# Queries of batches 3 to 7 transposed by DMA, and the row maxima split in the TensorE matmuls, in a gated cross-attention block

## What was changed

For batches 3 to 7 one transposing DMA from `q_nat` to `q_stack`, issued by SyncE in step b - 2 after the DMAs of the maxima, replaces TensorE's 16 transposes and the two copies. The scores of these batches wait for that DMA, and so does GpSimd before it writes the same half of `q_nat` again. VectorE only rounds the maxima to bf16 (`max_high`); TensorE forms the remainder, fp32 maximum times the identity plus `max_high` times minus the identity, in PSUM. A few instructions of the last step and the steps behind it change places, and the number of `keep_warm` matmuls changes.

```diff
-    WARM = (12, 4, 2)
+    WARM, WARM_FRONT = (12, 4), (2, 2, 6, 2)
-    WARM_MAX, WARM_MID, WARM_SLOTS = 3, 3, (1, 2)
+    WARM_MAX, WARM_TURN, WARM_MID, WARM_SLOTS = 3, 1, 3, (1, 2)
...
-                if p == Q_AT[k > 0] and k + 1 < B:
+                if p == Q_AT[k > 0] and k + 1 < Q_BY_PE:      # Q_BY_PE = 3
                     fills.append(("q", k + 1, 0))
...
+        def in_count(b):
+            return 16 * len(range(b, Q_BY_PE - 1, -2))
...
@@ sync
-                    for e in range(2):
-                        row = e * HALF_ROWS + STACK
-                        sp.dma_start(q_stack[row:row + MP, b, :],
-                                     max_T[e * MP * PG:(e + 1) * MP * PG, b % 2, :]).then_inc(max_out[b % 2], 16)
+                    for part in range(MP):
+                        row = STACK + part
+                        sp.dma_start(q_stack[row:row + HALF_ROWS + 1:HALF_ROWS, b, :],
+                                     max_T[part * 2 * PG:(part + 1) * 2 * PG, b % 2, :]).then_inc(max_out[b % 2], 16)
+                b = k + 2
+                if Q_BY_PE <= b < B:
+                    sp.wait_ge(q_split, 5 * b)
+                    sp.dma_start(q_stack[:, b, :].rearrange("p (h s) -> p h s", s=S), q_nat[:, b % 2].rearrange("s h c d -> s (h c d)"),
+                                 transpose=True).then_inc(q_in[b % 2], 16)
@@ gpsimd, split_q
-                    if b >= 2:
+                    if b >= Q_BY_PE + 2:
+                        pool.wait_ge(q_in[b % 2], in_count(b - 2))
+                    elif b >= 2:
                         pool.wait_ge(q_tr, 2 * (b - 1))
@@ scalar
-                    last = nc.scalar.activation(max_T[:, s, :], misc_b[0:2 * MP * PG, 0:S], ACT.Copy)
+                    last = nc.scalar.activation(max_T[:, s, :], misc[0:2 * MP * PG, 0:S], ACT.Copy)
...
+            act.wait_ge(const_done, 2)
+            nc.scalar.activation(minus_b[:], ident_b[:], ACT.Copy, scale=-1.0).then_inc(minus_done, 1)
             keys(0)
...
             exps(B - 2, 4)
+            exps(B - 2, 5)
             evacuate(("max", B - 1))
-            exps(B - 2, 5)
@@ vector: split_max(k, 0), split_max(k, 1) give way to high_max(k)
+            def high_max(b):
+                dve.wait_ge(a_free, PAIRS * (b + 1))
+                if b >= 2:
+                    dve.wait_ge(misc_full, turn_no[("max", b - 2)] + 1)
+                nc.vector.tensor_reduce(max_high[:, b % 2], neg_max[:, b % 2].unsqueeze(2), AX.X, ALU.max).then_inc(max_step, 1)
@@ vector, step 7: row_max(7, 3) and high_max(7) come ahead of
@@ move_weights, stats2_of(3, ...) and x_scales(2, 7)
@@ tensor, turn "max"
-                    if n < 2:
-                        keep_warm(7, WARM_MAX)
-                    pe.wait_ge(max_step, 2 * (n + 1))
-                    last = nc.tensor.transpose(misc_b[0:2 * MP * PG, 0:S], max_parts[:, s].rearrange("s e i g -> s (e i g)"), ident_b[:])
+                    if n < B - 1:
+                        keep_warm(7, WARM_MAX if n < 2 else WARM_TURN)
+                    if n == 0:
+                        pe.wait_ge(minus_done, 1)
+                    pe.wait_ge(a_free, PAIRS * (n + 1))
+                    nc.tensor.matmul(misc[2 * PG:4 * PG, 0:S], neg_max[:, s], ident[:], start=True, stop=False)
+                    pe.wait_ge(max_step, n + 1)
+                    nc.tensor.matmul(misc[2 * PG:4 * PG, 0:S], max_high[:, s], minus_b[:], start=False, stop=True)
+                    last = nc.tensor.matmul(misc[0:2 * PG, 0:S], max_high[:, s], ident_b[:], start=True, stop=True)
@@ tensor, scores_a
-                pe.wait_ge((q_low, q_high)[p // 2], b + 1)
+                if b < Q_BY_PE:
+                    pe.wait_ge((q_low, q_high)[p // 2], b + 1)
+                else:
+                    pe.wait_ge(q_in[b % 2], in_count(b))
...
+                    if (k, p) == (0, PAIRS - 1):
+                        keep_warm(6, 2)
...
                     if k == 0:
-                        keep_warm(6, WARM[2])
+                        keep_warm(6, WARM_FRONT[p])
```

More of the change, by code:

```diff
@@ L49, in build @@
     OFF = KV // 2
-    Q_AT = (PAIRS - 1, 1)
+    Q_AT, Q_BY_PE = (PAIRS - 1, 1), 3
     SLOTS = DOWN + B
@@ L109, in build @@
         neg_max = sb("neg_max", [P, 2, 2 * PG])
-        max_parts = sb("max_parts", [P, 2, 2, MP, PG], BF16)
+        max_high = sb("max_high", [P, 2, 2 * PG], BF16)
         max_T = sb("max_T", [2 * MP * PG, 2, S], BF16)
+        minus_b = sb("minus_b", [P, P], BF16)
         probs = sb("probs", [P, PRING, G * S])
@@ L166, in build @@
         ln1_step, ln1_pool = sem("ln1_step"), sem("ln1_pool")
+        q_in = [sem("q_in0"), sem("q_in1")]
         q_first, q_split, q_tr, q_low, q_high = sem("q_first"), sem("q_split"), sem("q_tr"), sem("q_low"), sem("q_high")
         misc_full, misc_free = sem("misc_full"), sem("misc_free")
+        minus_done = sem("minus_done")
         a_full, a_free, max_step, max_out = sem("a_full"), sem("a_free"), sem("max_step"), [sem("max_out0"), sem("max_out1")]
@@ L682, in _ @@
                             exps(*scores_at(k, u))
-                    if p == Q_AT[k > 0] and k + 1 < B:
+                    if p == Q_AT[k > 0] and k + 1 < Q_BY_PE:
                         queries(k + 1)
@@ L818, in row_max @@
                 if p == 0 and b >= 2:
-                    dve.wait_ge(max_step, 2 * (b - 1))
+                    dve.wait_ge(misc_full, turn_no[("max", b - 2)] + 1)
                 at = 2 * (fill_no["s", b, p] % 2)
@@ L1003, in _ @@
                     denominators(k - 3)
-                if 1 <= k and k + 1 < B:
+                if 1 <= k and k + 1 < Q_BY_PE:
                     queries(k + 1)
@@ L1013, in _ @@
                 x_scales(x_b, 6)
[L1014 to L1023, removed]
+                if k < B - 1:
+                    if x_batch(k - 4) is not None:
+                        stats2_of(x_batch(k - 4), 0)
+                    if pair and k:
+                        stats1_of(2 * pair + 1, 0)
+                    x_scales(x_b, 7)
+                    if x_batch(k - 4) is not None:
+                        stats2_of(x_batch(k - 4), 1)
+                    if pair and k:
+                        stats1_of(2 * pair + 1, 1)
+                if k < B - 1 and turns[k][6] and turns[k][6][0] == "w":
                     move_weights(turns[k][6][1])
                 row_max(k, 3)
+                if k == B - 1:
+                    move_weights(turns[k][6][1])
                 weights_step(k, 3)
-                split_max(k, 0)
-                split_max(k, 1)
+                high_max(k)
                 if k == 0:
@@ L1034, in _ @@
                 weights_step(k, 4)
+                if k == B - 1:
+                    stats2_of(3, 0)
+                    x_scales(2, 7)
+                    stats2_of(3, 1)
             for i in range(4):
@@ L1326, in _ @@
                     if k == 0:
-                        keep_warm(6, WARM[2])
+                        keep_warm(6, WARM_FRONT[p])
             scores_b(B - 2, 4)
+            scores_b(B - 2, 5)
             outputs(B - 3)
             turn_of(("max", B - 1))
-            scores_b(B - 2, 5)
             turn_of(("xq", 2))
```

## What the kernel has to compute

```python
q = layernorm(x)                               # x (8, 128, 256)
qh = q.reshape(B, S, KV, G, D).transpose(0, 2, 3, 1, 4)
kh = ctx.reshape(B, S, KV, D).transpose(0, 2, 1, 3); vh = kh
weights = softmax(einsum('bkgsd,bktd->bkgst', qh, kh) / sqrt(D))
x = x + tanh(g_xattn) * einsum('bkgst,bktd->bkgsd', weights, vh)   # heads merged
x = x + tanh(g_ffn) * ffn(layernorm(x))        # bit_linear: gate, value, out
```

## Where the time went without the edit

| | |
|---|---|
| time, median of 3 runs | 134.43 us (133.36 to 134.57) |
| the profiled execution's own time | 134.37 us |
| its span in the trace | 132.4 us |
| busy: PE, DVE, ACT, POOL | 115.4, 109.2, 91.0, 100.8 us |
| mean granted TensorE clock | 0.973 of full speed |
| chain that ended last, by engine | PE 42%, DVE 18%, ACT 15%, POOL 9%, issue 8%, DMA 4% |

### Profiler output for the unedited kernel

The page is one execution under the profiler, slowest core; times in us unless marked ns, Lnnn a source line. Parts: engine busy times, 40 slices in busy tenths (PEclk is TensorE's granted clock), DMA queues, the critical chain, the costliest instruction groups (busy, mean ns, idle before and its releaser), DMA issues.

```text
span 132.4 us, 3185 instructions
## 1 busy us (share of the span) xinstructions
PE 115.4 (87%) x1055; PEld 65.7 (50%) x1059; DVE 109.2 (82%) x260; ACT 91.0 (69%) x180; POOL 100.8 (76%) x173
## 2 busy tenths in 40 slices
PE   3988599799989989798996997989999999897881
PEld 3966487575454444453543353342335455453770
DVE  5988995768887869999799987796899897879951
ACT  3056516999889777876974767789599768967310
POOL 7328898989988994999849986788485899599600
PEclk9999959999999999999999679999999999999999
DMA  5669920000000000000000000000000001110112
GB/s 104 144 272 413 389 72 2 2 7 5 0 5 10 0 10 0 1 3 0 10 0 0 7 11 0 5 2 2 0 7 0 0 0 40 40 35 10 65 56 79
DMA packets 5241, 5.99 MB, mean 45 GB/s; under 512 B 2538, under 2 KB 4714, under 8 KB 4970
## 3 DMA queue, kind: packets, MB, share of 16 engines
q1 hardware_dynamic: 4042, 5.41, 11.7%
q10 hardware_dynamic: 1184, 0.39, 1.2%
HBM read 4.60 MB, written 1.05 MB: 43 GB/s over the span
## 4 chain that ended last, share of the span: by engine, by line
PE 42%; DVE 18%; ACT 15%; POOL 9%; issue 8%; DMA 4%; SPq 1%; ACTq 0%; POOLq 0%; DVEq 0%
PE ps L1252 8%; PE ps L1231 7%; DVE neg_max L821 6%; PE ps L1298 5%; ACT probs L590 5%; PE ps L1292 5%; PE ps L1214 4%; PE ps L1258 3%; DMA ctx_sb<-in_ctx 3%; PE ps L1190 2%; ACT q_stack L609 2%; ACT hqT L734 2%; PE ps L1202 2%; PE ps L1238 2%; PE ps L1269 2%
## 5 line engine op out<-in xcount | busy, mean ns | idle before, releaser
L821 DVE TENSOR_REDUCE neg_max<-ps 128x8 f32<-128x1024 f32 x32 | 38.8, 1216 | 7.1 <-PE ps L1202 7.0
L590 ACT ACTIVATE probs<-ps 128x512 f32<-128x512 f32 x64 | 35.7, 603 | 5.0 <-PE ps L1214 4.1
L1214 PE MATMUL ps<-q_stack,k_stack 50*128 50x512 bf16 x64 | 19.7, 392 | 3.0 <-ACT probs L590 1.5
L1298 PE MATMUL ps<-ones 128*128 128x128 f32 x106 | 17.8, 321 | 2.1 <-POOL ident_b L309 2.1
L1231 PE MATMUL ps<-probs,v_tiles 128*32 128x512 f32 x128 | 17.9, 632 | 0.0
L1298 PEld LDWEIGHTS ps<-ones 128*128 128x128 f32 x106 | 15.6, 227 | 3.2 <-POOL ident_b L309 2.1
L1252 PE MATMUL ps<-gvT,xqT 128*128 128x512 bf16 x60 | 16.5, 380 | 0.8 <-ACT gate L597 0.6
L1202 PEld LDWEIGHTS ps<-k_stack,q_stack 48*128 48x128 bf16 x256 | 9.1, 98 | 14.7 <-issue 13.7
L1202 PE MATMUL ps<-k_stack,q_stack 48*128 48x128 bf16 x256 | 14.4, 226 | 2.1 <-DVE neg_max L821 1.3
L917 DVE TENSOR_TENSOR w_sb<-gate,ps 128x512 f32<-128x512 f32 x16 | 10.8, 676 | 3.2 <-ACT gate L597 3.1
L734 ACT ACTIVATE hqT<-ps 128x512 bf16<-128x512 bf16 x15 | 8.2, 593 | 7.3 <-PE ps L1269 7.3
(11 more groups left out here) (129 smaller groups left out, 238.3 us busy)
## 6 DMA issues: line engine op xcount, KB each, us to landing
w_sb<-in_L_ffn_gate_w SPq DMA_DIRECT2D x1, 1024.0 KB, 9.5
w_sb<-in_L_ffn_val_w SPq DMA_DIRECT2D x1, 1024.0 KB, 12.5
w_sb<-in_L_ffn_out_w SPq DMA_DIRECT2D x1, 1024.0 KB, 11.8
out<-y SPq DMA_DIRECT2D x7, 128.0 KB, 1.7
x_sb<-in_x SPq DMA_DIRECT2D x1, 512.0 KB, 10.4
ctx_sb<-in_ctx ACTq DMA_DIRECT2D x1, 256.0 KB, 3.9
x_sb<-in_x SPq DMA_DIRECT2D x2, 128.0 KB, 3.2
x_sb<-in_x SPq DMA_DIRECT2D x1, 256.0 KB, 4.0
```

What stands on the lines that cost most here:

```text
L590: nc.scalar.activation(probs[:, n % PRING, :], ps[:, 4 + n % 2, :], ACT.Exp, scale=SCALE).then_inc(exp_done, 1)
L821: nc.vector.tensor_reduce(neg_max[:, b % 2, :].rearrange("s (e pg) -> s e pg", e=2)[:, :, p * G:(p + 1) * G], ps[:, at:at + 2, :].rearrang ...
L1214: nc.tensor.matmul(ps[:, 4 + n % 2, :], k_stack[row:row + ROWS, b, p, :], q_stack[row:row + ROWS, b, p * G * S:(p + 1) * G * S], start=Tru ...
L1298: nc.tensor.matmul(ps[:, bank, 0:P], ones[:], ones[:], start=True, stop=True)
```

## Timing with the edit

New time over old: 0.9874, so faster.

| | before | after |
|---|---|---|
| time, median of 20 runs | 134.43 us (132.26 to 134.98) | 132.61 us (130.98 to 137.58) |
| ratio to before, 95% interval | | 0.9874 (0.9829 to 0.992) |
| span of the first trace, its mean granted clock | 132.4 us, 0.973 | 135.7 us, 0.937 |
| span of a second trace, its mean granted clock | | 129.2 us, 0.998 |

The kernel became faster by 1.3%. Executions of both kernels differ by the clock that TensorE was granted, so the kernels are compared at the upper clock: at a mean of 0.996 or more eight runs of the change took 130.98 to 131.16 us, median 131.07, and eleven of the kernel before, run beside the experiments, 131.90 to 133.09 us, median 132.72. That is 1.65 us or 1.2%.

What follows compares the result with a forecast made beforehand. The prediction took four nearly full engines waiting for each other as the bound, with GpSimd leaving at most about 0.6 us a step. It summed 134.4 - 3.0 - 1.2 = 130.2, say 130.3 us, 8 times in 10 between 127 and 136.5.

Steps and rivals of the forecast that it cites:

- Four engines nearly full, no single one sets the pace, and GpSimd's work unchanged: Attention steps: of 8.00 us TensorE busy 7.27, GpSimd 7.41, ScalarE 7.12, VectorE 6.64; their in-order lists wait for each other.
- ScalarE and TensorE stand on the chain of waits most: Attention steps: no engine sets the pace alone, but these two were said to be on the chain of waits most.
- 0.6 us a step, 3.0 us over five steps, from the free time of GpSimd: Steps preparing batches 3 to 7: of 5.3 us of ScalarE copies removed, about 0.6 us a step reaches the end.
- 0.2 us for each of six shorter ways of the maxima, 1.2 us: Between last maximum and the maxima's transposition: removing VectorE's second part, 0.46 us on average, gains about 0.2 us each time.
- The feed-forward stays as it is: The part after the attention was expected to stay unchanged.
- A slow transposition as the way to the other side: SyncE's queue: an 8 us transposition delays maxima about 3 us in five steps, near 145 us; chance of slower 0.21.
- The range: Whole kernel: 127 to 136.5 us, 8 times in 10.
- the likeliest case, 130.3 us: Whole kernel: predicted time 130.3 us, with chance 0.67 of faster by over 1%.

## Review

### Why the prediction had the direction right and the size wrong

**The main cause.** The kernel became 1.3% faster because five transposing DMAs take q's transposes and copies off TensorE, ScalarE and VectorE. With these DMAs alone undone it took 133.07 us at the upper TensorE clock, no faster than the kernel before (132.72); with them 131.07. They won no more than 2.00 us because GpSimd, whose work is unchanged, sets the pace from 50 to 63 us, and the rest of the change won nothing. With 6.2 us of weight rounding taken from GpSimd, the changed kernel gained another 1.41 us and the kernel before only 0.47.

- **Four engines nearly full, no single one sets the pace, and GpSimd's work unchanged.** The last part is right: GpSimd's busy time between the same two points of the attention was 36.49 us with TensorE's transposes and 36.55 us with the DMAs, while TensorE's fell from 40.72 to 36.23 and ScalarE's from 35.46 to 31.24. That ScalarE and TensorE stand on the chain of waits most was misread: in the kernel before VectorE has 18% of it and ScalarE 15%, and from 51.38 to 64.40 us GpSimd stands on it alone. One engine did set the pace there.
- **0.6 us a step, 3.0 us over five steps, from the free time of GpSimd.** This is one failing step: the DMAs brought 2.00 us (131.07 for 133.07), of which 1.88 from batch 2 to batch 6 (41.46 for 43.34). The 0.59 us a step was an average of idle time over 8 us, but GpSimd's idle time does not lie where it is needed: from 50.2 to 62.9 us it works without a gap, and VectorE then waits 1.81 us for it with the next row maximum behind that wait. What the other engines win before that point ends as a longer wait: with the maxima of batch 1 sent ahead of the transposition, 1.8 us earlier (28.07 for 29.83), batch 3 started 1.51 us earlier, the wait grew to 2.77 us, and 0.37 us were left.
- **0.2 us for each of six shorter ways of the maxima, 1.2 us.** This is the other failing step: no gain shows. The kernel with everything but the DMAs was slower than the one before, 133.07 for 132.72 us, ratio 1.0058 (1.0005 to 1.011). VectorE's subtraction took 0.46 us on average between 26 and 80 us, but TensorE comes to the maxima in its own order, mostly after the subtraction has ended: over eight batches it waited for it three times, 1.8 us in all. In its place the chain of waits holds 0.62 us of TensorE matmuls where it held 0.17. That these matmuls ate up the gain is argued from the chain and not shown: the maxima, the `keep_warm` matmuls among them and the new order of the last step were not run apart.
- **The feed-forward stays as it is.** Nearly: from the first up-projection to the end 43.34 us before and 43.71 after, with the changed order of instructions there. The DMAs have no part in it, without them it is 43.73.
- **A slow transposition as the way to the other side.** The mechanism exists, in small: a transposition occupies SyncE's queue for up to 1.9 us and lands after 4.4, not 8 us. Only the maxima of batch 1 went out much later, 1.7 us, and TensorE waited 1.44 us. Sending them first removed that wait; the median of ten runs stayed where it was (132.58 us), at granted clocks of 0.949 to 0.987, so what it is worth at the upper clock is open.
- **The range.** The median of 132.61 us lies inside 127 to 136.5, because the range was drawn wide; the likeliest case, 130.3 us, lies below even the fastest run, 130.98. It was reckoned from 134.4 us, a time of the kernel before at a granted clock of 0.973; at the upper clock the forecast gain of 4.1 us stands against a measured 1.65.

### What to carry to other kernels

Where all engines are near full, work taken from three of them is worth no more than the fourth lets through, and that is read from its longest unbroken stretch and who waits at its end, not from its mean busy share: here a mean idle time of 7% hid 12.7 us without a gap. A step that leaves one engine's list for another's has to be priced on the chain of waits, since a subtraction that TensorE waited for in three steps of eight was traded for matmuls that stand in TensorE's list in every step, and no gain shows. Undo each part of a change alone before praising the whole: here one part carried all of the gain, and the rest together took some of it back.

### What the runs showed of the hardware

- A transposing DMA of 512 KB from SBUF to SBUF took SyncE's queue 1.44 to 1.94 us to issue in the two traces of the change, during which later DMAs of the queue did not go out (the maxima ready at 28.09 us went out at 29.83), and landed after 4.3 to 6.0 us. The windows view around one of them, three stretches of 1 us:

```profile
60.70:61.70 1.00, 1.00 (x16) 0.67 (x13) 0.47 (x1) 0.62 (x2) 0.77 (x3) 1.00 0.84 165
61.70:62.70 1.00, 1.00 (x8) 0.37 (x10) 0.00 (x0) 1.00 (x5) 0.87 (x2) 1.00 1.17 215
62.70:63.70 1.00, 1.00 (x16) 0.23 (x8) 0.66 (x4) 0.97 (x2) 0.94 (x2) 1.00 0.81 152
```

  The last two columns are the DMA engines' share and GB/s: the share reaches 1.17 at 215 GB/s, with small DMAs of the maxima among them, where the loads from HBM at the start moved up to 408 GB/s in a slice of the same trace. The Trainium skill (Advanced Engine Details and Errata, section X-Bar Transpose (TRN2)) says that transposing DMAs are as fast as regular ones; against those loads this trace does not agree, and no run here has a plain DMA of 512 KB from SBUF to SBUF beside it.
- The granted clock differs between executions of one kernel. The change ran at means from 0.937 (137.5 us) to 1.0 (131.0 us), the kernel before at 0.969 to 0.999. Between 30 and 34 us TensorE was busy 2.58 of 4.00 us in the first trace of the change and 2.56 in the second, at a clock of 1.00 in both; from 34 to 40 us the first was granted 0.55 and then 0.50, the lower level, and the second 1.00 as before.
